# Two-layer decoder on eight cores: first stage in four transfers, expert buffers without waits, seven raw heads, halved weighings

**Trace summary.** One profiled execution on the slowest core, in us unless ns is written; L12 is line 12 of the kernel. 1 busy time (PEld: TensorE's weight loads), 2 busy tenths in 40 slices (PEclk: granted clock), 3 DMA queues, 4 the chain that ended last, 5 costly groups with the idle time before them and its releaser, 6 DMA issues.

```text
span 223.7 us, 4146 instructions; the slowest of 8 cores (215.4 to 223.7 us)
## 1 busy us (share of the span) xinstructions
PE 193.7 (87%) x1354; PEld 168.7 (75%) x1354; DVE 167.2 (75%) x402; ACT 107.5 (48%) x361; POOL 115.4 (52%) x125
## 2 busy tenths in 40 slices
PE   6594999989969999999689989999999998757871
PEld 5451766666859899999679888999999997645750
DVE  0399479886786447497156799999999977699874
ACT  2007848896530163345140577778686856132020
POOL 3095265865533239548510466776868762155231
PEclk9996599999999999899969999999999999999996
DMA  4781897000400199542992059989887000000001
GB/s 110 211 219 30 214 261 316 0 3 0 141 1 3 43 184 357 180 161 33 263 328 108 3 188 288 317 219 307 242 292 244 27 3 1 0 0 3 0 0 47
DMA packets 19845, 29.90 MB, mean 134 GB/s; under 512 B 3024, under 2 KB 9456, under 8 KB 19824
## 3 DMA queue, kind: packets, MB, share of 16 engines
q1 hardware_dynamic: 19824, 29.64, 44.4%
HBM read 29.34 MB, written 0.29 MB: 132 GB/s over the span
## 4 chain that ended last, share of the span: by engine, by line
PE 61%; DVE 18%; DMA 6%; issue 5%; POOL 4%; ACT 2%; SPq 2%; POOLq 0%; DVEq 0%
PE scores L85 17%; PE scores L74 5%; PE bank L985 5%; PE bank L1375 5%; PE scores L477 4%; PE bank L322 4%; PE bank L729 3%; DMA p_w<-in_a_w 3%; DMA a_wv_raw<-in_a_wv 3%; PE scores L1346 3%; PE bank L1365 3%; POOL ln_rstd L169 2%; PE scores L626 2%; PE scores L469 2%; PE scores L1867 1%
## 5 line engine op out<-in xcount | busy, mean ns | idle before, releaser
L407 ACT ACTIVATE a_probs<-scores,a_negmax 128x128 f32<-128x128 f32 x64 | 22.5, 378 | 8.4 <-DVE a_negmax L414 8.4
L1140 POOL TENSOR_TENSOR a_w_lo<-a_w_full,a_w_hi 128x512 fp32r<-128x512 f32 x16 | 20.7, 1292 | 9.2 <-ACT a_w_hi L1130 9.2
L387 POOL TENSOR_TENSOR a_scaled<-a_probs,a_factor 128x1024 f32<-128x1024 f32 (+1 forms) x8 | 17.0, 2123 | 12.9 <-DVE a_factor L444 12.9
L169 POOL TENSOR_TENSOR ln_rstd<-ln_var_eps,minus_half 128x1 f32<-128x1 f32 x12 | 6.6, 558 | 32.9 <-DVE ln_var_eps L129 32.9
L828 POOL TENSOR_TENSOR m_w_lo<-m_w_raw,m_w_hi 128x1024 fp32r<-128x1024 f32 x8 | 19.0, 2376 | 8.5 <-ACT m_w_hi L820 6.8
L1115 DVE TENSOR_TENSOR a_w_full<-a_w_raw 128x512 f32<-128x512 f32 x16 | 19.0, 1188 | 4.2 <-DMA a_w_raw<-in_a_w 4.2
L1212 POOL TENSOR_TENSOR a_normed<-a_probs,a_recip 128x256 f32<-128x256 f32 x16 | 11.4, 710 | 17.7 <-DVE a_recip L1273 17.7
L1233 ACT ACTIVATE a_probs<-scores,a_negmax 128x128 f32<-128x128 f32 x32 | 11.5, 363 | 14.6 <-DVE a_negmax L1262 14.6
L1867 PE MATMUL scores<-ones 128*128 128x128 f32 x112 | 16.0, 292 | 1.1 <-DVE ones L2008 1.1
L85 PE MATMUL scores<-XTh,m_w_hi 128*128 128x256 f32 x64 | 14.2, 304 | 2.9 <-DVE m_hid L943 2.9
L322 PEld LDWEIGHTS bank<-p_xT,p_w 128*128 128x128 f32 x80 | 11.2, 219 | 6.6 <-issue 3.6
(11 more groups left out here) (240 smaller groups left out, 620.6 us busy)
## 6 DMA issues: line engine op xcount, KB each, us to landing
a_w_raw<-in_a_w SPq DMA_DIRECT2D x16, 512.0 KB, 5.1
m_w_raw<-in_m_w SPq DMA_DIRECT2D x8, 512.0 KB, 7.4
a_wv_raw<-in_a_wv SPq DMA_DIRECT2D x8, 512.0 KB, 6.2
a_o_raw<-in_a_wo SPq DMA_DIRECT2D x16, 256.0 KB, 3.4
c_toep<-c_rows_dram SPq DMA_DIRECT2D x1, 2048.0 KB, 14.0
m_w_down<-in_m_down SPq DMA_DIRECT2D x8, 256.0 KB, 4.2
p_w<-in_a_w SPq DMA_DIRECT2D x5, 256.0 KB, 6.5
n_wo<-in_a_wo SPq DMA_DIRECT2D x1, 512.0 KB, 5.2
```

The costliest lines, as they stand in the source:

```text
L387: nc.gpsimd.tensor_tensor(scaled[:, u % 2, 0:n, :], probs[:, u % 3, 0:n, :], factor[:, u % 2, 0:n].unsqueeze(2).broadcast_to([P, n, T]), A ...
L407: nc.scalar.activation(probs[:, k % 3, r, :], s_all[k % 2][:, r * T:(r + 1) * T], ACT.Exp, bias=negmax[:, k % 2, r:r + 1], accum_out=sums[ ...
L1140: nc.gpsimd.tensor_tensor(w_lo[:, h % RING, :, :], w_full[:, h % 2, :, :], w_hi[:, h % RING, :, :].bitcast(F32), ALU.subtract).then_inc(wl ...
```

**Timings so far.**

| | us |
|---|---|
| median of 3 runs (lowest, highest) | 223.29 (223.04, 224.15) |
| the profiled run | 225.44 |
| its span, core 6 | 223.7 |
| spans of the eight cores | 215.4 to 223.7 |
| TensorE busy | 193.7 (87%) |
| VectorE busy | 167.2 (75%) |
| GpSimd busy | 115.4 (52%) |
| ScalarE busy | 107.5 (48%) |

**Computes.**

```python
# layer 0, attention: 16 query pairs, 4 key pairs, rows of 16
s1 = einsum(q1, k1) * scale + mask;  s2 = einsum(q2, k2) * scale + mask
lam = exp(sum(lambda_q1 * lambda_k1)) - exp(sum(lambda_q2 * lambda_k2)) + LAMBDA_INIT
out = (softmax(s1) - lam * softmax(s2)) @ v
out = (out - mean) * rsqrt(var + EPS) * gn_w + gn_b     # per head
x = layernorm(x + out * (1 - LAMBDA_INIT) @ Wo)
# layer 0, experts: y = sum over the top 2 of gate_e * (act(x @ g_e) * (x @ u_e)) @ down_e
```

**Modification.**

- **First stage.** One tensor `p0_in`, one row of 3586 floats per partition, comes in four transfers (525, 524, 524 and 262 KB). The lambdas come as 16 x 4 floats; their products, exponentials and sign are made by ScalarE, their sum by one matmul; the masking of keys moves to ScalarE. For the first five items the rotation is two operations of 128 columns, the first in place in PSUM, and the add reads PSUM and SBUF.
- **Expert slots.** Eight raw and eight down slots, so SP issues all experts at once behind the Toeplitz rows.
- **Raw heads.** A ring of seven, three of them in the expert slots; heads 0 to 3 are issued together behind the convolution.
- **Weighing.** After each weighing VectorE adds the two halves of its result in SBUF (`dve_halve`, 256 columns), and TensorE sums 4 slices per group instead of 8. The pieces come in another order.
- **Head normalisation.** Batch 0 goes to ScalarE, piece by piece signalled. Router scalings stand earlier in VectorE's order, and both layer norms of batch 0 and 1 have their normalisation earlier (LN_ATTN0 ahead of the third weighing, LN_CONV0 for batch 0 ahead of the second add).

```diff
+P0_LOADS = [(0, P0_AT["w1"]), (P0_AT["w1"], P0_AT["w3"]), (P0_AT["w3"], P0_AT["x1"]), (P0_AT["x1"], P0_SIZE)]
...
+    def load(sp, i):
+
+        first, end = P0_LOADS[i]
+        sp.dma_start(p0_in[:, first:end], inp["p0_in"][:, first:end]).then_inc(landed[i], 16)
...
+        if i < IN_PLACE:
+            nc.vector.tensor_tensor(ps[:, 0:T], ps[:, 0:T], trig[:, 0, :], ALU.mult).then_inc(roped, 1)
+            nc.vector.tensor_tensor(rot[:, i % 2, 1, :], ps[:, T:2 * T], trig[:, 1, :], ALU.mult).then_inc(roped, 1)
+        else:
+            nc.vector.tensor_tensor(rot[:, i % 2, :, :], ps[:, 0:2 * T].rearrange("p (a t) -> p a t", a=2), trig, ALU.mult)\
+                .then_inc(roped, 2)
...
+    def mask_keys(act, b):
+
+        act.wait_ge(added, b * NW + 1)
+        for r in range(2):
+            last = nc.scalar.activation(kz[:, b, r, :], K[:, b, :], ACT.Copy, scale=row_mask[:, r:r + 1])
+        last.then_inc(kz_done, 1)
...
+    PARTS = [(0, 0, 0), (0, 1, 0), (1, 0, 0), (1, 1, 0), (0, 0, 1), (0, 1, 1), (1, 0, 1), (1, 1, 1)]
...
+    def dve_halve(dve, n):
+
+        b, lb, half = PARTS[n]
+        w = weighted[:, b, lb, :, half * HC // 2:(half + 1) * HC // 2, :]
+        dve.wait_ge(products, n + 1)
+        nc.vector.tensor_tensor(w[:, 0:HD // 2], w[:, 0:HD // 2], w[:, HD // 2:HD], ALU.add).then_inc(halved, 1)
+
     def pe_sum(pe, b, lb):
 
-        pe.wait_ge(products, max(PARTS.index((b, lb, half)) for half in range(2)) + 1)
-        for i in range(HD):
+        pe.wait_ge(halved, max(PARTS.index((b, lb, half)) for half in range(2)) + 1)
+        for i in range(HD // 2):
...
     def sync(sp, e):
-        if e >= RAW:
-            sp.wait_ge(wlo_done, e - RAW + 1)
-        sp.dma_start(w_raw[:, e % RAW, :, :], inp["m0_w"][e]).then_inc(w_in[e % RAW], 16)
+        sp.dma_start(w_raw[:, e, :, :], inp["m0_w"][e]).then_inc(w_in[e], 16)
...
+    W_EXPERT = {4: 2, 5: 3, 6: 4}
+    WV_EXPERT = {2: 5, 3: 6}
+    O_EXPERT = {4: 7, 5: 7, 6: 8}
...
-            for e in range(3):
+            for e in range(E0):
                 mo["sync"](sp, e)
                 mo["sync_down"](sp, e)
-            mo["sync"](sp, 3)
-            mo["sync_down"](sp, 3)
 
             sp.wait_ge(cv["added"], B)
-            mo["sync"](sp, 4)
             k1["sync_decay"](sp)
             a1["sync_bias"](sp)
-            a1["sync"](sp, 0)
-            a1["sync"](sp, 1)
-            for e in range(5, E0):
-                mo["sync"](sp, e)
-                mo["sync_down"](sp, e - 1)
-            mo["sync_down"](sp, E0 - 1)
-            a1["sync"](sp, 2)
-            a1["sync"](sp, 3)
+            for h in range(4):
+                a1["sync"](sp, h)
             f1["sync"](sp)
```

More of the change, by code:

```diff
@@ L198, in projections0, with part @@
     EARLY = 3
[L199 to L204, removed]
+    IN_PLACE = 5
+    rot = m.sb("p0_rot", [P, 2, 2, T])
+    at = P0_AT
+    def part(name, n):
+        return p0_in[:, at[name]:at[name] + n]
+    w = [part(f"w{n}", DT * 2 * P).rearrange("p (k c) -> p k c", k=DT) for n in range(NW)]
+    w.append(part(f"w{NW}", DT * P).rearrange("p (k c) -> p k c", k=DT))
+    xT = [part(f"x{b}", DT * T).rearrange("p (k t) -> p k t", k=DT) for b in range(B)]
+    trig = part("tables", 2 * T).rearrange("p (a t) -> p a t", a=2)
+    row_mask = p0_in[:, at["tables"] + 2 * T:at["tables"] + 2 * T + 2]
+    lam_in = m.sb("p0_lam_in", [DH0, 4])
+    lam_prod = m.sb("p0_lam_prod", [DH0, 2])
     lam_exp = m.sb("p0_lam_exp", [P, 2])
@@ L208, in projections0 @@
     v_ps = bank[7]
-    w_in = [m.sem(f"p0_w_in{i}") for i in range(NW + 1)]
-    x_in = [m.sem(f"p0_x_in{b}") for b in range(B)]
-    const_in = m.sem("p0_const_in")
+    lam_ps = bank[5][:, 0:2]
+    landed = [m.sem(f"p0_landed{i}") for i in range(len(P0_LOADS))]
     lam_in_done = m.sem("p0_lam_in_done")
@@ L273, in dve_first @@
+    def mask_keys(act, b):
[3 more added lines that the diff above has]
+        last.then_inc(kz_done, 1)
     def dve_first(dve):
[L274 to L277, removed]
+        for i in range(EARLY):
             rotate(dve, i)
             add(dve, i)
[L281 to L285, removed]
@@ L594, in dve_affine @@
         nc.vector.tensor_tensor(shift[:, b, :], offset[:, :], drop[:, b, :], ALU.subtract).then_inc(affine_done, 1)
-    def dve_normalise(dve, b):
-        dve.wait_ge(affine_done, 4 * b + 4)
-        for j in range(NJ):
-            last = nc.vector.tensor_scalar(yT[:, b, j, :], oT_ps[b][:, j * T:(j + 1) * T], scale[:, b, j:j + 1],
-                                           shift[:, b, j:j + 1], ALU.mult, ALU.add)
-        last.then_inc(y_done[b], 1)
     def act_normalise(act, b):
@@ L781, in moe0 @@
     const_in = m.sem("m0_const_in")
-    w_in = [m.sem(f"m0_w_in{i}") for i in range(RAW)]
-    down_in = [m.sem(f"m0_down_in{i}") for i in range(DOWN)]
+    w_in = [m.sem(f"m0_w_in{e}") for e in range(E)]
+    down_in = [m.sem(f"m0_down_in{i}") for i in range(E // 4)]
     whi_done = m.sem("m0_whi_done")
@@ L1051, in attn1 @@
     w_in = [m.sem(f"a1_w_in{i}") for i in range(RAW)]
-    o_in = [m.sem(f"a1_o_in{i}") for i in range(RAW)]
-    wv_in = [m.sem(f"a1_wv_in{i}") for i in range(2)]
     const_in = m.sem("a1_const_in")
@@ L1083, in inside, with landed @@
         return 0 <= k < N
+    W_EXPERT = {4: 2, 5: 3, 6: 4}
+    WV_EXPERT = {2: 5, 3: 6}
+    O_EXPERT = {4: 7, 5: 7, 6: 8}
+    def landed(h):
+        return sum(16 * (3 - g % 2) for g in range(h % RAW, h + 1, RAW))
     def sync_bias(sp):
```

260 lines of the change are left out of this document (138 added, 122 removed).

**Forecast.** The slowest core bounds the kernel, cut into five stretches: 36.0 + 36.5 + 41.4 + 68.5 + 32.1 = 214.5; with 0.8 for the slowest core and 1.7 around the span, 217.0 us, range 212 to 221.

**Outcome.** Faster: a run takes 2.5% less time than it did.

Over 20 runs each, the changed kernel stands at 0.9747 of the kernel before (95% interval 0.9712 to 0.9782), about 5.7 us less. That ratio leaves out executions in which cores fell behind: five of the 20 have none, and they took 217.84 to 218.74 us, while the median of all 20 is 222.75 against 225.01. What sets the other fifteen apart is part of the finding, and the profiled execution (223.4 us, span 221.5) is one of them.

A forecast was written before the change was run, and what follows sets the result against it.

The forecast's parts named there:

- I expect the clock to hold: Projections and attention units: VectorE's late adds go, so core 6's TensorE keeps its clock from 16 to 28 us; 4.2 off.
- The rival on the slower side: First stage: TensorE stays at 1.2 GHz after cold matmuls, costing up to 8.9 us, total 225.9; chance 0.06.
- A, first maxima: Start of the stretch up to the last unit's maxima: first row maxima at 10.6 instead of 15.52, a gain of 4.9.
- A, backlog: Attention units: GpSimd's two pairs delay the first weighted products and late adds can be held; 1.9 us taken back.
- A, the add in PSUM: Start: reading one operand from PSUM, the add avoids GpSimd's pairs, 1.7 off; VectorE would allow maxima at 9.5, TensorE 10.6.
- B, the halving: Last unit's maxima to second normalisation after convolution: end 1.6 later with halvings, plus 1.2 for lost clock; 36.5 in all.
- B, scalings: Same stretch after attention: two router scalings move ahead to where VectorE waits anyway; 2.2 us off.
- B, head normalisation: Same stretch after attention: it leaves VectorE, but the convolution stores then gate ScalarE; credited with nothing.
- C: Experts, between the normalisations after convolution and after experts: no wait for raw weights, 41.4 instead of 46.08, bounds 40.9 and 46.
- experts unchanged: Rival: raw weights still miss their time, the expert stretch keeps 3.5 of its 4.7 us, total 220.5; chance 0.08.
- D: Normalisations after experts to first residual add of layer 1's attention: stays 68.5, could gain up to 1 if weights were late.

The follow-up runs named there:

- e4: Changed kernel with ten instead of six matmuls on ones ahead of the first projection; 216.97 to 218.81 us, ratio to before 0.9627.
- e9: Changed kernel with the old rotation (add of two SBUF operands) for the first five items and ten matmuls on ones ahead; one run, 220.00 us.
- e1: Changed kernel without the eight halvings, TensorE summing all eight slices per group; four times, 214.47 to 233.71 us.
- c4_order: Changed kernel without halvings, ten matmuls on ones ahead, batch 0's product with Wo again before batch 1's averages; median 213.99 us, ratio to before 0.9469.
- c3_best: Changed kernel without the eight halvings and with ten matmuls on ones ahead of the first projection; median 215.11 us, ratio to before 0.9541.
- e3: Changed kernel with fourteen more matmuls on ones where TensorE waits for halvings before its sums; two runs, 222.59 and 234.42 us.
- e2: Changed kernel with GpSimd's low part of expert 2 moved behind the second layer norm after the convolution; two runs, 224.53 and 236.34 us.
- e5: Changed kernel with SP's waits before expert loads restored, heads 0 and 1 ahead of experts 5 to 7; one run, 227.48 us.
- e6: Changed kernel with seven raw-head slots, but SP waiting for a head's products as a ring of four would; one run, 232.55 us.
- e8: Kernel before with ten instead of six matmuls on ones ahead of the first projection; ratio to before 0.9997.

**Why the forecast came out as it did.**

**The time.** 217.0 was forecast, within 212 to 221; the runs without a core that fell behind took 217.8 to 218.7. But in fifteen of 20 runs a core did, and the median of all lies above the range. The step that failed is "I expect the clock to hold": it did on seven cores and not on the eighth. The rival on the slower side had the mechanism, TensorE at 1.2 GHz from a start with few matmuls ahead, and priced it at 8.9 us for 25 us. It lasted to about 23 us and cost some 6. The forecast gave it 0.06, much too little. What I argued against it, TensorE's idle quarter in 16 to 28 us, is another way to lose the clock; that one did go: the granted clock is 1.00 there on all eight cores.

**A, first maxima.** Forecast 10.6, measured 11.4 to 15.3 on the cores that recovered. The arrival of the data was right at best (first projection at 4.7 to 6.0 against 4.6), but most cores ran the first three projections at half clock. With the first three projections at full clock e4 has 11.1 to 11.2 on three cores, 0.5 to 0.6 us above the forecast.

**A, backlog.** 1.9 us were charged for GpSimd's pairs. From the first to the last maxima core 6 took 23.4 us, seven units of 3.37 are 23.6: no backlog there. This term was too large by all of it and cancelled the late first maxima. The pairs did begin later than I took (10.3 rather than 9.3); their end was hidden.

**A, the add in PSUM.** I credited 1.7 us of a VectorE path; e9 against e4 gives 0.4 to 0.7 us at most, because TensorE sets the start, which the forecast's own 10.6 against 9.5 had said.

**B, the halving.** The forecast's growth of 1.6 + 1.2 = 2.8 us mixes three parts, and only their sum came near. The 2.8 subtracted below is what halved sums save: from the last weighing to the end it took 7.31 before, and the forecast left 4.5.

| part of B | forecast, us | measured, us |
|---|---|---|
| halvings alone | 3.3 + 2.4 + 1.2 - 2.8 = 4.1 | 3.0 (e1) |
| scalings and earlier normalisations | 0.9 - 2.2 = -1.3 | 0.0 (c4_order: 33.75 against 33.74) |
| new place of the product | 0 | 1.05 (c4_order against c3_best) |
| sum | 2.8 | 4.1 (3.6 to 4.6 on the eight cores) |

Inside the first line, halvings took 3.4 us (3.3 forecast), holds in two of them 2.7 (2.4 for one), the clock about 1 (1.2; e3). That low parts hold the halving is shown by e2. In the rows a sum that starts inside GpSimd's operation ends just behind it, while a weighing with one operand in PSUM goes on. The rule of the Trainium skill (SBUF — State Buffer, section "SBUF: two separate sides") agrees, both low parts included: the second hold that it allowed for came, though the first was only a partial one, since the halving started 1.2 us into the low part.

**B, scalings.** The credit of 2.2 us did not come. The scalings did shrink (two of 0.22 us in c4_order), but the third weighing, which now stands behind the second normalisation, starts 22.4 us into B in c4_order and 22.3 in the kernel before.

**B, head normalisation.** "Nothing" was the term that failed. I took the new place of the product for neutral. TensorE's averages of batch 1 now stand ahead of the product of batch 0 and wait for a square of two SBUF operands, which lasts 1.47 us on VectorE, beside the low part. c4_order against c3_best prices it at 1.05 us.

**C.** The wait was named rightly and e5 brings it back. The size was 1.2 us short: 40.2 instead of core 7's 41.4. The forecast calls core 7 a core "with no such wait", and that was misread. VectorE's waits there from 74.5 to 116 us (us in total, times, longest):

```profile
DVE a_w_full L1115 <- DMA a_w_raw<-in_a_w: 1.1, 1, 1.1
DVE a_wv_full L1120 <- DMA a_wv_raw<-in_a_wv: 1.0, 1, 1.0
```

I took the best sample for the floor. The rival "experts unchanged" is out.

**D.** 68.5 was taken as unchanged, with up to 1 us to gain; it fell to 67.9 on core 6 and by 1.0 to 2.3 us on the others. That nothing waits for weights there nearly held for core 6 (0.8 us of VectorE's waits before), not for core 3, which waited 3.2 us before, no longer waits and gained 2.3. e6 shows that weights matter there, but does not split ring from semaphore.

**What to carry to other kernels.**

Work moved from TensorE to VectorE is paid three times when the new operation reads two SBUF operands: its own time (3.4 us here), the holds beside GpSimd (2.7), and TensorE's clock while it waits (about 1). Look in the order at what else stands behind such an operation. And when a first transfer grows, ask what TensorE does until it lands and until the next one does: four more matmuls on ones took a lottery of 6 us out of the start in all 16 runs of three kernels (e4, c3, c4), though one core of e9 still lost the clock.

**What the runs showed of the hardware.**

Core 6 of the kernel before ties the duration of the projections to the level. First its projections, then its window of 22 to 24 us with a granted clock of 0.50 (columns as in e8):

```profile
15.78 1.16 PE L322 MATMUL bank<-p_xT,p_w 128*128 128x128 f32 x8
23.39 3.78 PE L322 MATMUL bank<-p_xT,p_w 128*128 128x128 f32 x16
...
22.00:24.00 2.00, 1.95 (x9) 1.16 (x8) 0.50 (x1) 1.95 (x12) 1.89 (x1) 0.50 0.86 218
```

Sixteen passes took 3.78 us there, and 3.79 on core 0 of e1 in its slow start. But the granted clock in the windows does not show the slow start. Core 7 of the changed kernel in 16 to 28 us, then core 2:

```profile
16.00:28.00 12.00, 11.90 (x58) 7.63 (x56) 6.49 (x14) 6.95 (x39) 4.80 (x5) 1.00 0.72 161
...
16.00:28.00 12.00, 11.63 (x77) 7.41 (x78) 11.76 (x24) 10.83 (x61) 9.28 (x8) 1.00 0.87 214
```

Both read 1.00, but core 7 made 58 matmuls in as much busy time as core 2's 77, and its projections took 2.08 us against 1.16. Here the duration of a known matmul tells the level where the granted figure does not. In e2_low_late a normalisation (L155, one SBUF tensor and two columns of scalars) was also held, for 2.0 us beside a low part.
